# Eight batches side by side in the recurrent states, and three products on fp16 pairs

### What is the reference?

```python
h = relu(einsum('ts,bsh->bth', adj, x @ Wg0 + bg0))
h = relu(einsum('ts,bsh->bth', adj, h @ Wg1 + bg1))
for p in range(1, 5):
    nw = 128 // p
    wins = h[:, :nw * p, :].reshape(B * nw, p, 128)
    last = lstm_last(Wih[p-1], Whh[p-1], bih[p-1], bhh[p-1], wins)   # gates i, f, g, o; p steps
    h = h.at[:, arange(nw) * p + (p - 1), :].set(last.reshape(B, nw, 128))
out = layernorm(x + h)
```

### What was edited?

The states lie in blocks of 8 batches (`BI` 8), so that a unit of p = 2, 3, 4 is one block. `agg2` writes `h0` by node and then batch (it reads PSUM turned), so that units of p = 1 write runs of 4 in `H`. `lin1`, `lin2` and `agg2` become three fp16 products each, with the weights and the adjacency split once and a new VectorE pass per chunk (`Lagg1`, `Llin1`, `Llin2`) that makes the remainder from PSUM. `lin1.3` moves to ScalarE, `apply1.2` to VectorE, other helper work changes its engine, and all order lists are new.

```diff
-BI = 4
+BI = 8
...
 AWAY = {
-    "c1": {"p": {"310"}},
-    "fc": {"p": {"321", "330+", "331+", "420", "420+", "430"}},
-    "hi": {"a": {"110", "112", "113", "310", "310+", "311", "320+", "330+", "420+", "421", "421+", "430+", "431", "431+", "440", "441", "441+"}},
-    "lo": {"p": {"220", "310+", "311+", "320", "320+", "321", "411", "421", "421+", "431+", "441", "441+"}},
+    "c1": {"p": {"110", "311", "311+"}},
+    "fc": {"p": {"320", "320+", "321+", "440+", "441"}},
+    "hi": {"a": {"113", "210", "220", "320", "321", "321+", "330+", "331", "411+", "420+", "421", "421+", "430", "431", "431+", "440", "441", "441+"}},
+    "lo": {"p": {"210", "220", "420", "420+", "421+", "430", "441", "441+"}},
     "agg1": {"a": {0, 1, 2, 3}},
-    "lin1": {"a": {0, 1, 2}},
+    "lin1": {"a": {0, 1, 2, 3}},
     "lin2": {"a": {0, 1, 2, 3}},
-    "apply1": {"a": {1, 2, 3}},
+    "apply1": {"a": {1, 3}},
...
-            return batches(H[:, g % 2, part, :], u)      # p = 1: (t b) written as b, t
+            return places(H[:, g % 2, part, :], u)       # p = 1: written as t, b
...
+            def paired_products(o, stat, mov, first):
+                for b in range(CB):
+                    at = slice(b * P, (b + 1) * P)
+                    mm(o[:, at], stat[:, 0, at], mov[:, 0, :], first, False)
+                    mm(o[:, at], stat[:, 0, at], mov[:, 1, :], False, False)
+                    last = mm(o[:, at], stat[:, 1, at], mov[:, 0, :], False, True)
+                return last
...
                     elif kind == "lin1":
-                        pe.wait_ge(*chunk_done("agg1", v_s, g, j))
+                        pe.wait_ge(vl_d, chunk_no(g, j))
                         mm(o, bias1_w[:], bias1_x[:, :, :].rearrange("p b c -> p (b c)"), True, False)
-                        mm(o, wg[:, 0, :], opB[:, cols(j)], False, True).then_inc(lin1_t, 1)
+                        mm(o, wgh[:, 0, 0, :], opB[:, j, 0, :], False, False)
+                        mm(o, wgh[:, 0, 1, :], opB[:, j, 0, :], False, False)
+                        mm(o, wgh[:, 0, 0, :], opB[:, j, 1, :], False, True).then_inc(lin1_t, 1)
                     elif kind == "lin2":
...
-                        node_products(o, opA, wg[:, 1, :], j, False).then_inc(lin2_t, 1)
+                        paired_products(o, opA[:, j, :, :], wgh[:, 1, :, :], False).then_inc(lin2_t, 1)
                     elif kind == "agg2":
-                        pe.wait_ge(*chunk_done("lin2", s_s, g, j))
-                        node_products(o, opB, adj_t, j, True).then_inc(agg2_t, 1)
+                        pe.wait_ge(sl_d, chunk_no(g, j))
+                        paired_products(o, opB[:, j, :, :], adjh, True).then_inc(agg2_t, 1)
...
                     elif kind == "agg2":
                         act.wait_ge(agg2_t, chunk_no(g, j))
-                        a(h0[:, j, 0, :], ps[:, j, :], ACT.Relu).then_inc(h0h_a, 1)
+                        a(by_four(h0[:, j, 0, :]), timed(ps[:, j, :]), ACT.Relu).then_inc(h0h_a, 1)
...
+                    elif kind == "Lagg1":
+                        dve.wait_ge(*chunk_done("agg1", v_s, g, j))
+                        low(opB[:, j, 1, :], ps[:, j, :], opB[:, j, 0, :], 1.0).then_inc(vl_d, 1)
+                    elif kind == "Llin1":
+                        dve.wait_ge(*chunk_done("lin1", r_s, g, j))
+                        v.scalar_tensor_tensor(out=opA[:, j, 1, :], in0=ps[:, j, :], scalar=0.0, in1=opA[:, j, 0, :],
+                                               op0=ALU.max, op1=ALU.subtract).then_inc(rl_d, 1)
+                    elif kind == "Llin2":
+                        dve.wait_ge(*chunk_done("lin2", s_s, g, j))
+                        low(opB[:, j, 1, :], ps[:, j, :], opB[:, j, 0, :], 1.0 / (WS * WS)).then_inc(sl_d, 1)
```

More of the change, by code:

```diff
@@ L103 @@
 PE_FIRST = """
-    norm1.0- norm1.1- norm1.2- norm1.3- warm.9 warm.9 agg1.0 agg1.1 lin1.0 lin1.1 norm1.0 norm1.1 lin2.0 agg1.2
-    lin2.1 agg1.3 agg2.0 lin1.2 lin1.3 input.110 norm1.2 norm1.3 agg2.1 lin2.2 lin2.3 agg2.2 input.111 agg2.3
+    norm1.0- norm1.1- norm1.2- norm1.3- warm.9 warm.9 agg1.0 agg1.1 lin1.0 lin1.1 norm1.0 agg1.2 lin2.0 agg1.3
+    norm1.1 agg2.0 lin1.2 lin2.1 input.110 agg2.1 norm1.2 lin1.3 lin2.2 norm1.3 input.111 lin2.3 agg2.2 agg2.3
     input.112 input.113 input.210 input.211 input.220 hidden.220 input.221 hidden.221"""
@@ L107 @@
 PE_LOOP = """
-    agg1.0 agg1.1 agg1.2 input.310 agg1.3 lin1.0 lin1.1 lin1.2 lin1.3 input.311 norm1.0 input.320 norm1.1
-    hidden.320 input.321 hidden.321 input.330 hidden.330 lin2.0 norm1.2 input.331 lin2.1 hidden.331 agg2.0 lin2.2
-    norm1.3 input.410 agg2.1 lin2.3 input.411 input.420 agg2.2 hidden.420 agg2.3 input.421 hidden.421 input.110
+    agg1.0 agg1.1 agg1.2 agg1.3 input.310 input.311 input.320 lin1.0 lin1.1 hidden.320 norm1.0 input.321 norm1.1
+    hidden.321 lin2.0 lin2.1 input.330 hidden.330 lin1.2 agg2.0 input.331 hidden.331 lin1.3 norm1.2 input.410
@@ L111 @@
+    lin2.2 agg2.1 input.411 norm1.3 input.420 lin2.3 agg2.2 hidden.420 agg2.3 input.421 hidden.421 input.110
     input.430 hidden.430 input.111 input.431 hidden.431 input.112 input.113 input.440 hidden.440 input.210
-    input.441 hidden.441 input.211 input.220 hidden.220 norm2.0 norm2.1 input.221 norm2.2 hidden.221 norm2.3"""
+    input.441 hidden.441 input.211 norm2.0 norm2.1 input.220 hidden.220 norm2.2 input.221 hidden.221 norm2.3"""
 PE_LAST = """
-    agg1.0 agg1.1 agg1.2 input.310 agg1.3 lin1.0 lin1.1 lin2.0 lin1.2 agg2.0 input.311 lin2.1 lin1.3 agg2.1 lin2.2
@@ L115 @@
[L115 to L119, removed]
@@ L120 @@
-    norm2.0 input.430+ hidden.430+ norm2.1 input.431+ hidden.431+ norm2.2 norm2.3 input.440+ hidden.440+ input.441+
-    hidden.441+ norm2.0+ norm2.1+ norm2.2+ norm2.3+"""
-ACT_FIRST = """
[L123 to L127, removed]
@@ L128 @@
-ACT_LOOP = """
[L129 to L138, removed]
@@ L139 @@
-ACT_LAST = """
[L140 to L155, removed]
@@ L156 @@
-DVE_FIRST = """
[L157 to L162, removed]
@@ L163 @@
-DVE_LOOP = """
[L164 to L173, removed]
@@ L174 @@
-DVE_LAST = """
-    c1.311 lin1.3 h.310 h.311 lo.310 agg2.0 ig.320 fc.320 cell.320 agg2.1 h.320 lo.311 agg2.2 agg2.3 ig.321 hi.320
-    c1.110 cell.321 c1.111 h.110 h.111 c1.112 lo.110 hi.111 h.321 lo.111 hi.321 h.112 c1.113 h.113 fc.330 lo.112
-    lo.113 ig.330 c1.210 cell.330 fc.331 h.210 h.330 ig.331 hi.330 c1.211 hi.210 lo.210 lo.330 cell.331 h.211 h.331
-    hi.331 hi.211 ig.220 c1.410 lo.211 fc.220 cell.220 h.410 lo.331 hi.410 fc.221 h.220 lo.410 hi.220 ig.221
-    cell.221 c1.411 h.221 hi.221 lo.221 c1.310+ h.411 ig.420 h.310+ hi.411 cell.420 c1.311+ h.311+ fc.421 h.420
-    hi.420 ig.421 lo.420 hi.311+ cell.421 ig.320+ fc.320+ ig.430 h.421 cell.320+ fc.321+ cell.430 h.320+ ig.321+
-    cell.321+ h.430 fc.431 h.321+ hi.321+ lo.321+ ig.330+ cell.330+ ig.431 cell.431 hi.430 lo.430 h.330+ ig.331+
-    lo.330+ cell.331+ h.431 h.331+ hi.331+ fc.440 lo.331+ c1.410+ h.410+ hi.410+ c1.411+ lo.410+ ig.440 lo.431
-    cell.440 h.440 ig.420+ h.411+ cell.420+ hi.411+ lo.411+ lo.440 ig.441 fc.441 h.420+ cell.441 fc.421+ lo.420+
-    ig.421+ sum2.0 cell.421+ stats2.0 h.441 h.421+ ig.430+ fc.430+ sum2.1 stats2.1 cell.430+ moments2.0.a
-    moments2.0.b fc.431+ h.430+ ig.431+ moments2.0.c cell.431+ lo.430+ sum2.2 stats2.2 sum2.3 fc.440+ h.431+
-    ig.440+ moments2.0.e cell.440+ stats2.3 h.440+ moments2.1.a hi.440+ moments2.1.b lo.440+ fc.441+ ig.441+
-    moments2.1.c cell.441+ sum2.0+ stats2.0+ sum2.1+ h.441+ stats2.1+ moments2.1.e moments2.0+.a moments2.0+.b
-    apply2.2 sum2.2+ moments2.0+.c sum2.3+ stats2.2+ stats2.3+ moments2.0+.e moments2.1+.a moments2.1+.b
-    moments2.1+.c apply2.3 moments2.1+.e apply2.2+ apply2.3+"""
@@ new lines @@
+    agg1.0 agg1.1 input.310 agg1.2 agg1.3 input.311 input.320 lin1.0 lin1.1 lin1.2 lin2.0 hidden.320 lin2.1 lin1.3
+    agg2.0 lin2.2 agg2.1 lin2.3 input.321 agg2.2 agg2.3 hidden.321 input.110 input.111 input.112 input.330
+    hidden.330 input.113 input.210 input.331 hidden.331 input.211 input.220 input.410 hidden.220 input.411
+    input.221 hidden.221 input.420 hidden.420 input.310+ input.421 hidden.421 input.311+ input.320+ hidden.320+
+    input.430 hidden.430 input.321+ hidden.321+ input.431 hidden.431 input.330+ hidden.330+ input.331+ hidden.331+
@@ new lines @@
+    input.440 hidden.440 input.410+ input.441 input.411+ hidden.441 input.420+ hidden.420+ norm2.0 input.421+
+    hidden.421+ norm2.1 input.430+ hidden.430+ norm2.2 input.431+ norm2.3 hidden.431+ input.440+ hidden.440+
+    input.441+ hidden.441+ norm2.0+ norm2.1+ norm2.2+ norm2.3+"""
+ACT_FIRST = """
+    yT.0- yT.1- yT.2- yT.3- yT.0 apply1.1- yT.1 agg1.0 agg1.1 lin1.0 lin1.1 apply1.3- agg1.2 lin2.0 yT.2 agg1.3
+    agg2.0 lin1.2 lin2.1 gates.110.ig yT.3 agg2.1 tanh.110 lin1.3 lin2.2 gates.110.o gates.111.igo lin2.3 agg2.2
+    tanh.111 agg2.3 gates.112.igo gates.113.ig tanh.112 gates.113.o tanh.113 gates.210.i hi.113 gates.210.go
```

(78 more changed lines are left out.)

56 lines of the change are left out of this document (29 added, 27 removed).

### What does the profiler show before the change?

One profiled execution on the slowest core, in us unless ns is written; L12 is line 12 of the kernel. 1 busy time (PEld: TensorE's weight loads), 2 busy tenths in 40 slices (PEclk: granted clock), 3 DMA queues, 4 the chain that ended last, 5 costly groups with the idle time before them and its releaser, 6 DMA issues.

```text
span 818.0 us, 14774 instructions
## 1 busy us (share of the span) xinstructions
PE 776.2 (95%) x4999; PEld 511.7 (63%) x4999; DVE 655.5 (80%) x1632; ACT 663.1 (81%) x1352; POOL 135.6 (17%) x126
## 2 busy tenths in 40 slices
...
GB/s 242 117 118 74 1 0 0 77 27 26 27 2 1 2 103 1 2 11 94 1 1 17 87 2 1 28 78 1 1 26 78 1 1 26 26 2 1 1 2 103
DMA packets 16047, 28.83 MB, mean 35 GB/s; under 512 B 2288, under 2 KB 3440, under 8 KB 15728
## 3 DMA queue, kind: packets, MB, share of 16 engines
...
...
## 4 chain that ended last, share of the span: by engine, by line
PE 51%; DVE 24%; ACT 17%; issue 4%; POOL 2%; SPq 1%; DMA 1%; POOLq 0%; DVEq 0%; ACTq 0%
PE ps L514 50%; ACT gbuf_x L773 4%; ACT gbuf_y L773 3%; DVE z L1025 3%; ACT z L813 2%; DVE lst_y L955 2%; DVE cell_x L993 2%; DVE z L1057 2%; PE ps L666 2%; DVE gbuf_x L1016 2%; POOL lmv_y L1090 1%; ACT z L773 1%; DVE cell_x L1009 1%; ACT gbuf_x L786 1%; ACT z L799 1%
## 5 line engine op out<-in xcount | busy, mean ns | idle before, releaser
L514 PE MATMUL ps<-z,W 128*128 128x256 f16 (+2 forms) x1872 | 322.3, 323 | 12.7 <-DVE z L1025 11.0
L514 PEld LDWEIGHTS ps<-z,W 128*128 128x128 f16 x1872 | 174.7, 97 | 139.5 <-DVE z L1025 15.5
L773 ACT ACTIVATE gbuf_y<-ps,gbias 128x256 f32<-128x256 f32 (+1 forms) x252 | 117.7, 511 | 17.1 <-PE ps L514 16.9
L773 ACT ACTIVATE gbuf_x<-ps,gbias 128x512 f32<-128x512 f32 (+2 forms) x194 | 118.8, 665 | 8.3 <-PE ps L514 7.9
L514 PE MATMUL ps<-hst_y,W 128*128 128x256 f16 (+1 forms) x840 | 117.0, 286 | 0.5
L773 ACT ACTIVATE z<-ps,gbias 128x256 f32<-128x256 f32 (+2 forms) x178 | 91.3, 576 | 18.7 <-PE ps L514 18.5
L514 PEld LDWEIGHTS ps<-hst_y,W 128*128 128x128 f16 x840 | 80.1, 97 | 25.8 <-DVE hst_y L1025 3.7
L514 PE MATMUL ps<-adj_t,z 128*128 128x128 f32 x512 | 65.9, 276 | 1.4 <-DVE z L984 0.7
L514 PEld LDWEIGHTS ps<-adj_t,z 128*128 128x128 f32 x512 | 61.7, 191 | 5.4 <-ACT gbuf_x L773 1.6
L514 PE MATMUL ps<-hst_x,W 128*128 128x512 f16 (+2 forms) x312 | 60.4, 343 | 0.0
L514 PE MATMUL ps<-z,hst_x 128*128 (+1 forms) x128 | 55.2, 593 | 1.7 <-ACT z L758 1.7
...
## 6 DMA issues: line engine op xcount, KB each, us to landing
...
```

The lines of the kernel that those rows point to most:

```text
L514: return pe.matmul(o, w, m, start=start, stop=stop, skip_group_check=True)
L773: a(gate_buf(u, q), gate_bank(g, u, q), ACT.Tanh if q == "g" else ACT.Sigmoid, bias=gbias[:, at:at + 1], scale=scale).then_inc(g_a[t], 1)
```

### What were the times without the change?

| what | value |
|---|---|
| time, median of 3 runs (lowest, highest) | 820.07 us (819.66, 820.73) |
| the profiled execution's own time | 819.79 us |
| its span in the trace | 818.0 us |
| TensorE (PE) busy | 776.2 us, 95% |
| VectorE (DVE) busy | 655.5 us, 80% |
| ScalarE (ACT) busy | 663.1 us, 81% |
| GpSimd (POOL) busy | 135.6 us, 17% |
| granted TensorE clock, mean over the span | 0.99 |
| chain that ended last, by engine | PE 51%, DVE 24%, ACT 17%, issue 4%, POOL 2% |

### What was expected?

TensorE was taken to bound the loop: 820 us less 20.5 us of its products plus 6 us of waits gave 805.5 us, and wider window runs brought it to 804 us, range 791 to 819 us.

### Did it help?

Faster: a run takes 5.4% less time than it did.

The changed kernel takes 776.11 us (median of four runs, 774.79 to 776.51) against 820.32 us before: a ratio of 0.9459, 95% interval 0.9443 to 0.9475. It is 44 us faster. The forecast was 804 us with a range of 791 to 819: the direction was right, the gain nearly three times as large.

What follows compares the result with a forecast made beforehand.

Steps and rivals of the forecast that it cites:

- TensorE sets the time: In the loop TensorE, busy 96.31 of 100 us against VectorE 84.07 and ScalarE 86.78, sets the time while those keep up.
- The three products save 20.5 us of TensorE: On TensorE, three fp16 matmuls per product save about 10.6 us in lin1, 5.3 in lin2, 4.6 in agg2.
- The shorter p = 1 remainders counted as VectorE load alone: On VectorE, mixed-row remainders fall from 1.149 to about 0.69 us, giving back some 15 us against 66 us of new passes.
- Waits grow by 6 us, as VectorE has more to do: TensorE's waits grow: 4 us in the loop and 2 us for the first group, with VectorE near 90 of 97 us.
- Wider runs in the windows give 1 or 2 us: Wider runs in the windows may take another 1 or 2 us off, from 805.5 to 804 us.
- Moves between engines are about even: In VectorE's load count, work moved between engines about balances; no size was given.
- The way to the other side: agg2's turned PSUM reads take twice as long, VectorE fills, TensorE waits at every convolution: near 830 us; slower overall 0.17.

### Why was the prediction wrong in size?

**The main cause.** The gain of 44 us has three parts, each shown by a run. About half is the layout: put alone into the kernel before, with fp32 products and old orders, it made it 21.7 us faster (797.47 us), and taken alone out of the changed kernel it cost 20.7 us (796.14 us, ratio 0.9712). The fp16 pairs are worth 16 us (790.64 us without them, ratio 0.9655 against 0.9459), and the new orders and engines 6.8 us (797.47 us with the layout alone, 790.64 us with these as well). In the layout of the changed kernel, the larger part is the p = 1 states written in runs: with blocks of 4 but runs still written, the changed kernel took 779.45 us, with the states turned as they are written 796.14 us, a difference of 16.7 us. TensorE's wait for VectorE's remainders is 6.1 us in the first and 18.7 us in the second. With the old orders the layout's 22.6 us of span were 9.0 us of TensorE's idle and 13.6 us of its busy time, and no run divides them further.

**TensorE sets the time: right.** It was busy about 97 of 100 us in the loop before and 97 to 99 after, and the 43.5 us of span are 33.8 us of busy and 9.7 us of idle time.

**The three products save 20.5 us of TensorE: right in sum, which is luck in part.** By their rows they saved 21.0 us, but errors in both directions cancelled. lin1 was put at 10.6 and saved 6.8 us, because its fp16 matmuls of 512 columns cost 25.9 / 96 = 0.270 us and not the 0.230 us of the row it was sized from. lin2 and agg2 were put at 5.3 and 4.6 us and saved 7.1 each (some 0.6 us of agg2's in agg1's rows): 26.6 / 384 = 0.069 us a product against 0.074.

**The shorter p = 1 remainders counted as VectorE load alone: the step that failed.** The forecast set "some 15 us" that they give back against the new load of VectorE, found VectorE still short of full, and put nothing on TensorE's path for them. The size was about right (19.8 us: 36.8 + 10.5 us before, 22.0 + 5.5 after). But the remainders were the largest item among TensorE's waits before, 11.0 of the 41.8 us that it sat idle, and this wait fell to 2.1 us with the layout alone. ScalarE's high parts of p = 1 shrank as well (1,352 to 630 ns in the row that holds only those, with the layout alone) and were not counted at all. So a term that stood in the sum as a set-off against load belonged on the path: writing these states in runs was worth 16.7 us of time in the changed kernel.

**Waits grow by 6 us, as VectorE has more to do: wrong sign.** TensorE's idle time shrank by 9.7 us. Adding work to VectorE does cost: 22 us of idle passes put into the changed kernel cost 7.4 us ahead of the p = 1 remainders and 5.7 us ahead of the layer norm's sums, and the pairs' own 66 us came with 3.5 us of idle time. But the layout, put alone into the kernel before, took 8.9 us off the wait for remainders, and the new orders and engines took off the 6.5 us for ScalarE's copy of agg1: with them and the layout, but without the pairs, that wait is gone.

**Wider runs in the windows give 1 or 2 us: too little.** The input products' rows are 8.2 us shorter than with blocks of 4 (a matmul of 256 columns 273 against 277 ns, of 336 columns 306 against 309), and the time 3 to 5 us.

**Moves between engines are about even: an omission.** The new orders were not priced either; together they are worth 6.8 us.

**The way to the other side, agg2's turned reads of PSUM at twice the time, did not happen.** Such a read takes 685 ns on VectorE and 608 ns on ScalarE, against 684 and 606 ns straight. VectorE did reach 94 of 100 us, about as forecast, and the kernel was faster all the same.

**What stays open.** That writing the p = 1 states turned costs the changed kernel 16.7 us is shown; the way in which it does is shown in part. Extra VectorE and ScalarE passes ahead of these states' remainders and high parts, without any turned write, gave 9.7 of the 16.7 us and 7.9 of the 12.6 us of waiting. The clock explains little: one execution with turned writes was granted 0.83 on average over 20 us in the first group, some 3.4 us lost, but executions with the same mean clock still differ by 15 us. That the passes fell short of the true lengths of the high parts fits the 5 to 6 us that are left, but that turned writes also disturb other engines wasn't ruled out. Nor are the passes a pure copy of the effect: GpSimd's remainders took 2,215 instead of 1,333 ns beside them, and TensorE waited 1.7 us for those.
